# Reordering GpSimd's work in a two-layer linear-attention kernel: roots first, residual additions in between, the x load in mid-step

## The chip, the cores and the metric

The kernel runs on one core of a Trainium2 chip. The metric is device time in microseconds (us). One launch computes all 16 batch rows through two layers. The core's engines run their own instruction streams and meet through semaphores: TensorE (PE), VectorE (DVE), ScalarE (ACT), GpSimd (POOL), and SyncE (SP), which issues most of the transfers.

## The reference

Two layers of conditioned linear attention, one after the other, over x of (16, 512, 512) in float32. Heads are 16 x 32 in the first layer and 8 x 64 in the second. Cut to what matters:

```
def layer(x, emb, mask, ...):
    xn = layernorm(x)                       # over the 512 features
    q, k, v = xn @ Wq + bq, xn @ Wk + bk, xn @ Wv + bv
    k = masked rows -> -inf ; v = masked rows -> 0
    q = softmax(q over a head's features) ; k = softmax(k over the 512 tokens)
    attn = k^T v per head ; y = q attn per head
    scale, shift = split(silu(emb) @ W_emb + b_emb)
    h = layernorm(y) * (1 + scale) + shift
    return x + silu(h) @ W_out + b_out      # the residual and the output bias
x = layer0(x) ; x = layer1(x)
```

## The kernel before

**Units and steps.** A unit is one batch row in one layer: units 0 to 15 are layer 0, units 16 to 31 layer 1, each of 512 tokens as four tiles (t = 0 to 3) of 128 x 512. Step u handles three units at once: the projections of unit u (A in the code), the second half of unit v = u - 1 (Bu), and the normalisation of x of unit u + 1 (N). Every engine walks through the same steps in an order that is written out by hand. Steps 0 to 17 are unrolled, 18 to 29 are a loop of two steps per pass, 30 and 31 are unrolled again, and step 31 also finishes its own unit. Every product is made of three float16 products (high and low halves), so each operand has to be split: ACT rounds to the high half, POOL or DVE subtracts to get the low half.

**PE in a step.** keys(0), attention of v, keys(1), ys(0), keys(2), ys(1), keys(3), ys(2), queries(0), ys(3), then values and queries in turn (v0 q1 v1 q2 v2 q3 v3), then output(0) to output(3) of v. In the trace the attention of a step is L1613, ys is L1633, everything else L1566. A projection of one tile is 12 matmuls of 128x512.

**POOL in a step** (all its tensor_tensor instructions are recorded on the helper line L481): four residual additions `xr = xin + bo` of unit u, which wait for the stores of unit u - 2 because they write the same buffer; x_std(u+1), three small instructions that make 1/std of the next x; y_std(t), two small instructions per tile of y; x_lo(t), the low half of the next x (tile xh); h_lo(t) (hhl); query_norm(t) (qf) and query_lo(t) (qhl); and mask_add (madd) at the end of the step. Its order is in the diff below. After h_lo(0) it is: query_norm(0), query_lo(0), h_lo(1), query_norm(1), query_lo(1), h_lo(2), h_lo(3), query_norm(2), query_lo(2), query_norm(3), query_lo(3), mask_add.

**DVE in a step** after ys(3): film_b(2) (L1152, yh from yh and gb), silu(0) (L1210, yh from th and yh), value low part (L1214), query sum (L1188), query max (L1174), query_part (L1193), query shift (L1183), reciprocal (L1198), silu(1), film_b(3), value low part, k_lo(0) (L1218), and so on; silu(2), silu(3). It ends with output(t) (L1224), which adds the product into xr. In layer 0, between output(2) and output(3), DVE makes all_masked (L1114), which waits for mask_add, and in some steps further work on the weights of layer 1 (at "written2").

**ACT in a step** takes x_norm and x_hi of the next x between the exponentials of the keys; h_hi(2) and h_hi(3) reuse the buffers of h_hi(0) and h_hi(1), and so wait until h_move(0) and h_move(1) have landed.

**SP** issues in one queue, in order: load_x (1 MB, x two units ahead), x_move(t), load_mask, then h_move(0), query_move(0), key_move(0), h_move(1), query_move(1), h_move(2), key_move(1), h_move(3), key_move(2), query_move(2), key_move(3), query_move(3), the film rows, and four stores of 256 KB. Each move is a DMA transpose of a split tile into the layout that PE reads; an instruction of SP that waits holds up all behind it. load_x(u+2) waits for all four residual additions of unit u:

```
                sp.wait_ge(act_xn, n0)
                sp.wait_ge(pool_xr, n0)
```

Of the kernel before, what the change touches and what calls it, by code (L numbers as in the profile page):

```python
# [12 lines left out]
NT, NC, NE = T // P, D // P, E // P  # L13
# [24 lines left out]
def build(nc, x, cond, mask0, mask1, w, vec, out):  # L38

    with ExitStack() as ctx:  # L40
# [212 lines left out]
        def _(sp):  # L253
# [58 lines left out]
            def h_move(v, t):  # L312
                n0 = count(sp, 4 * v + t + 1)
                n1 = count(sp, 4 * v - 3 + t)
                sp.wait_ge(s_rows, 16 * 2)
                sp.wait_ge(pool_hlo, n0)
                if reused(v, 1):
                    sp.wait_ge(pe_o, n1)
                elif t == 0:
                    sp.wait_ge(pe_film, 4)  # L320
                sp.dma_start_transpose(hT[:, :, :, P * t:P * t + P].rearrange("p a k n -> p (a k) n"),
                                       h_parts(v, t).rearrange("p a n -> p (a n)")).then_inc(s_ht[t], 16)
# [13 lines left out]
            def load_x(w, side, L, b):  # L336
                n0 = count(sp, 4 * w - 4)
                n1 = count(sp, 16 * (b + 1))
                sp.wait_ge(s_rows, 16 * 2)
                sp.wait_ge(act_xn, n0)  # L340
                sp.wait_ge(pool_xr, n0)
                if L == 1:
                    for t in range(NT):
                        sp.wait_ge(s_store[t], n1)
                sp.dma_start(xin[side][:, :, :], x_from[L][b]).then_inc(s_x, 16)
# [25 lines left out]
            def moves(u, side, A, Bu, N, N2):  # L371

                v = u - 1
                if Bu is None:
                    for t in range(NT):
                        x_move(1, t, 1)
                    load_x(2, 0, *N2)
                    load_mask(1, *N)
                    key_move(0, 0)
                    key_move(0, 1)  # L380
                    query_move(0, 0)
                    key_move(0, 2)
                    query_move(0, 1)
                    key_move(0, 3)
                    query_move(0, 2)
                    query_move(0, 3)
                    store_film_rows(0)
                    load_film_rows(0, *A)
                    return
                if N2:  # L390
                    load_x(u + 2, side, *N2)
                if N:
                    x_move(u + 1, 0, 1 - side)
                    x_move(u + 1, 1, 1 - side)
                    load_mask(u + 1, *N)
                    x_move(u + 1, 2, 1 - side)
                    x_move(u + 1, 3, 1 - side)
                if final(u):
                    key_move(u, 0)
                    key_move(u, 1)  # L400
                    h_move(v, 0)
                    key_move(u, 2)
                    key_move(u, 3)
                    query_move(u, 0)
                    h_move(v, 1)
                    query_move(u, 1)
                    load_film_rows(u, *A)
                    h_move(v, 2)
                    h_move(v, 3)
                    query_move(u, 2)  # L410
                    query_move(u, 3)
                    return
                if Bu:
                    h_move(v, 0)
                query_move(u, 0)
                key_move(u, 0)
                if Bu:
                    h_move(v, 1)
                query_move(u, 1)
                if Bu:  # L420
                    h_move(v, 2)
                key_move(u, 1)
                if Bu:
                    h_move(v, 3)
                key_move(u, 2)
                query_move(u, 2)
                key_move(u, 3)
                query_move(u, 3)
                load_film_rows(u, *A)
                if Bu:  # L430
                    store(v, 1 - side, *Bu)
# [47 lines left out]
        def _(pool):  # L479
# [39 lines left out]
            def x_lo(w, t):  # L519
                pool.wait_ge(act_xhi, 4 * w + t + 1)  # L520
                tt(x_parts(w, t)[:, LO, :], x_full(w, t), x_parts(w, t)[:, HI, :], ALU.subtract).then_inc(pool_xlo, 1)
# [8 lines left out]
            def step(u, side, A, Bu, N, extra={}):  # L530
# [50 lines left out]
                if A:  # L581
                    pool.wait_ge(s_x, 16 * (u + 1))
                    if A[0] == 1:
                        pool.wait_ge(s_bo, 16 * 2)
                    elif not reused(u, 2):
                        pool.wait_ge(pe_film, 3)
                    for t in range(NT):
                        residual(u, side, t)
                if N:
                    x_std(u + 1)  # L590
                if Bu:
                    y_std(0)
                if A and Bu:
                    value_scales()
                for t in range(NT):
                    if N:
                        x_lo(u + 1, t)
                    if Bu and t < 3:
                        y_std(t + 1)
                if Bu:  # L600
                    h_lo(0)
                if A:
                    query_norm(0)
                    query_lo(0)
# [1171 lines left out]
```

## Time and profile before

| | |
|---|---|
| Three runs | 1620.52 us median (1616.17 to 1620.58) |
| The profiled execution's own time | 1618.59 us |
| Its span, first to last instruction | 1616.4 us |
| PE busy | 1570.9 us (97%) |
| DVE busy | 1362.5 us (84%) |
| POOL busy | 1055.3 us (65%) |
| ACT busy | 815.9 us (50%) |
| Granted TensorE clock | 0.999 of full speed |
| DMA moved | 245.66 MB, mean 152 GB/s |

Busy time is counted once where instructions overlap. The span and what lies around it make the profiled execution's own time: 2.2 us lie outside the span. In rows of a timeline the columns are start in us, length in us, engine, line, operation, output<-input, shape and count; a bracket at the end gives the idle time of the engine just ahead and what ended it. A length counts from the engine's start on the instruction, so it holds any time in which the instruction itself is held up.

### The profile page before, as it was taken

What the parts mean: (1) busy time and instruction counts of PE and PEld (TensorE: products, weight loads), DVE (VectorE), ACT (ScalarE), POOL (GpSimd) and SP (SyncE); (2) the same over time, 40 slices, a digit from 0 to 9 for tenths busy, and PEclk for the clock granted to TensorE, in tenths of its full rate; (3) what the DMA queues carried; (4) which work ended last, traced back from release to release, by engine and by line L of the source; (5) the groups of instructions that cost most, each with busy time, mean ns of one, the idle gap of its engine ahead of it and who ended that gap; (6) DMA issues with size and microseconds to landing.
All of it is one profiled execution on the core that took longest, in us unless ns stands there. A gap on an engine that the chain in (4) does not pass through costs nothing.

```text
span 1616.4 us, 29082 instructions
## 1 busy us (share of the span) xinstructions
PE 1570.9 (97%) x9442; PEld 796.3 (49%) x9442; DVE 1362.5 (84%) x2588; ACT 815.9 (50%) x1460; POOL 1055.3 (65%) x1089
## 2 busy tenths in 40 slices
PE   7899999999999999999999999999999999999998
PEld 3445444555444554455544455455455555545554
DVE  6988787798888889898879887888888888888876
ACT  4664445444454444655546544445555544455532
POOL 3676666567665566667776766666776667667644
PEclk9999999999999999999999999999999999999999
DMA  9546887578765567656768575767666666766556
GB/s 294 113 110 154 206 176 153 117 177 210 146 134 126 144 150 150 134 141 141 160 163 169 112 157 147 159 141 171 137 147 151 156 162 149 149 151 142 122 113 143
DMA packets 598655, 245.66 MB, mean 152 GB/s; under 512 B 544822, under 2 KB 553030, under 8 KB 598556
## 3 DMA queue, kind: packets, MB, share of 16 engines
q1 hardware_dynamic: 591756, 234.98, 64.9%
q10 hardware_dynamic: 6800, 9.44, 1.8%
q8 instruction: 52, 0.85, 0.2%
q14 instruction: 47, 0.39, 0.1%
HBM read 76.44 MB, written 33.69 MB: 68 GB/s over the span
## 4 chain that ended last, share of the span: by engine, by line
PE 64%; DVE 14%; POOL 7%; issue 5%; DMA 5%; SPq 3%; ACT 2%; DVEq 0%; POOLq 0%; ACTq 0%
PE ps L1566 54%; PE ps L1613 4%; PE ps L1633 4%; DVE yh L1152 2%; POOL qf L481 2%; POOL xr L481 1%; POOL qhl L481 1%; DMA hT<-hhl 1%; DMA x_mid<-xr 1%; DVE yh L1210 1%; SPq L309 1%; DVE khl L1218 1%; DVE ybs L1133 1%; PE ps L1538 1%; POOL hhl L481 1%
## 5 line engine op out<-in xcount | busy, mean ns | idle before, releaser
L1566 PE MATMUL ps<-wsp,xT 128*128 128x512 f16 x3072 | 676.9, 379 | 10.6 <-DVE qf L1183 6.0
L1566 PEld LDWEIGHTS ps<-wsp,xT 128*128 128x128 f16 x3072 | 295.8, 98 | 366.4 <-DVE qf L1183 13.8
L1566 PE MATMUL ps<-xT,wsp 128*128 128x512 f16 x1536 | 353.8, 380 | 2.7 <-DMA xT<-khl 2.7
L1566 PE MATMUL ps<-wsp,hT 128*128 128x512 f16 x1536 | 340.3, 379 | 8.1 <-DMA hT<-hhl 7.2
L481 POOL TENSOR_TENSOR xr<-xin,bo 128x512 f32<-128x512 f32 x128 | 159.9, 1281 | 161.0 <-DMA out<-xr 81.4
L481 POOL TENSOR_TENSOR xh<-xh 128x512 f16<-128x512 f32 x126 | 149.6, 1187 | 147.8 <-ACT xh L697 146.9
L1566 PEld LDWEIGHTS ps<-wsp,hT 128*128 128x128 f16 x1536 | 148.5, 98 | 193.9 <-DMA hT<-hhl 18.2
L705 ACT ACTIVATE kf<-kf,nkmax 128x512 f32<-128x512 f32 x128 | 91.6, 716 | 295.1 <-DVE nkmax L1128 295.0
L1566 PEld LDWEIGHTS ps<-xT,wsp 128*128 128x128 f16 x1536 | 146.6, 98 | 163.0 <-issue 5.6
L481 POOL TENSOR_TENSOR qhl<-qf,qhl 128x512 f16<-128x512 f32 x126 | 149.6, 1187 | 95.1 <-ACT qhl L765 95.1
L481 POOL TENSOR_TENSOR qf<-qf,rq 128x512 f32<-128x512 f32 x128 | 181.2, 1415 | 36.8 <-DVE rq L1198 36.8
L481 POOL TENSOR_TENSOR hhl<-yh,hhl 128x512 f16<-128x512 f32 x126 | 169.5, 1353 | 13.0 <-ACT hhl L728 12.9
L765 ACT ACTIVATE qhl<-qf 128x512 f16<-128x512 f32 x126 | 79.5, 631 | 168.1 <-POOL qf L481 168.1
L690 ACT ACTIVATE xh<-xin,xnb,xr_std 128x512 f32<-128x512 f32 x126 | 101.3, 804 | 105.0 <-POOL xnb L517 105.0
L1152 DVE SCALAR_TENSOR_TENSOR yh<-yh,yr_std,gb 128x512 f32<-128x512 f32 x128 | 132.8, 1037 | 21.6 <-POOL yr_std L481 21.5
L710 ACT ACTIVATE qf<-qf,sc 128x512 f32<-128x512 f32 x128 | 91.7, 717 | 96.1 <-DVE qf L1183 92.4
L1128 DVE CUSTOM_DVE_ANT_0 kf<-ps,madd,sc 128x512 f32<-128x512 f32 x128 | 95.6, 747 | 52.1 <-PE ps L1566 41.7
L1224 DVE SCALAR_TENSOR_TENSOR xr<-ps,sc,xr 128x512 f32<-128x512 f32 x128 | 94.6, 742 | 52.7 <-PE ps L1566 52.5
L1210 DVE SCALAR_TENSOR_TENSOR yh<-th,yh 128x512 f32<-128x512 f32 x128 | 119.7, 955 | 0.1
L1633 PE MATMUL ps<-As,qT 128*128 128x128 f16 x1536 | 106.3, 219 | 12.5 <-issue 10.3
L1633 PEld LDWEIGHTS ps<-As,qT 128*128 128x128 f16 x1536 | 95.4, 98 | 43.7 <-issue 15.8
L1214 DVE SCALAR_TENSOR_TENSOR Vs<-ps,vms,Vs 128x512 f16<-128x512 f32 x128 | 94.6, 740 | 25.3 <-ACT Vs L755 25.3
(149 smaller groups left out, 2011.4 us busy)
## 6 DMA issues: line engine op xcount, KB each, us to landing
gb<-film_rows SPq DMA_DIRECT2D x32, 512.0 KB, 4.6
x_mid<-xr SPq DMA_DIRECT2D x64, 256.0 KB, 5.0
xin<-x_mid SPq DMA_DIRECT2D x16, 1024.0 KB, 5.4
out<-xr SPq DMA_DIRECT2D x64, 256.0 KB, 4.5
xin<-in_x SPq DMA_DIRECT2D x15, 1024.0 KB, 5.3
madd<-in_mask_BxS_ik SPq DMA_DIRECT2D x16, 256.0 KB, 3.6
wsp<-in_L_cond_W_emb ACTq DMA_DIRECT2D x4, 1024.0 KB, 5.7
madd<-in_mask_BxSx_fk SPq DMA_DIRECT2D x16, 256.0 KB, 3.4
```

Source lines behind the costliest of these rows:

```text
L481: return nc.gpsimd.tensor_tensor(o, a, b, op)
L690: nc.scalar.activation(x_full(w, t), xin[side][:, t, :], ACT.Identity, bias=xnb[:, 1, t:t + 1], scale=xr_std[:, t:t + 1]).then_inc(act_xn, 1)
L705: nc.scalar.activation(kf[:, c, :], kf[:, c, :], ACT.Exp, bias=nkmax[:, c:c + 1], scale=-1.0, accum_out=ksum[:, c:c + 1]).then_inc(act_ke, 1)
L710: nc.scalar.activation(qf[:, t % 3, :], qf[:, t % 3, :], ACT.Exp, scale=c1(A[0], CQ)).then_inc(act_qe, 1)
L765: nc.scalar.activation(q_parts(u, t)[:, HI, :], qf[:, t % 3, :], ACT.Copy).then_inc(act_qhi, 1)
L1128: nc.vector.tensor_tensor_reduce(out=kf[:, c, :], in0=ps[:, bank(order, "k", c), :], in1=madd[:, :], scale=c1(A[0], CK), scalar=FAR, op0=A ...
L1152: stt(yh[:, t, :], yh[:, t, :], yr_std[:, t:t + 1], gb[:, 1, :], ALU.mult, ALU.add).then_inc(dve_fb, 1)
L1210: stt(yh[:, t, :], th[:, t % 2, :], 1.0, yh[:, t, :], ALU.add, ALU.mult).then_inc(dve_h, 1)
L1214: stt(Vs[:, LO, t, :], ps[:, bank(order, "v", t), :], vms[:, t:t + 1], Vs[:, HI, t, :], ALU.mult, ALU.subtract).then_inc(dve_vlo, 1)
L1224: stt(xr[side][:, t, :], ps[:, YBANK[t], :], c1(Bu[0], CO), xr[side][:, t, :], ALU.mult, ALU.add).then_inc(dve_o, 1)
L1566: last = mm(ps[:, into, :], stationary(a, k), moving(b, k), start=(n == 0), stop=(n == 11))
L1633: last = mm(ps[:, ybank(v, t), P * c:P * c + P], qT[:, a, c, P * t:P * t + P], As[:, b, c, :], start=(n == 0), stop=(n == 2))
```

## The change

POOL no longer makes the four residual additions first. It makes x_std(u+1) and y_std(0) first, and the four additions are spread: after x_lo(1), after y_std(2), after y_std(3), and after h_lo(0). The waits ahead of them (for x, for the output bias) stay at the head of the step. SP issues load_x(u+2) after h_move(0) instead of at the head of the step. The first step (u = 0) and the instructions themselves are as before; only the order is changed, on POOL and on SP.

```diff
@@ SP, moves @@
-                if N2:
-                    load_x(u + 2, side, *N2)
                 if N:
                     x_move(u + 1, 0, 1 - side)
                     x_move(u + 1, 1, 1 - side)
...
                 if Bu:
                     h_move(v, 0)
+                if N2:
+                    load_x(u + 2, side, *N2)
                 query_move(u, 0)
                 key_move(u, 0)
@@ POOL, step @@
-                    for t in range(NT):
-                        residual(u, side, t)
+
                 if N:
                     x_std(u + 1)
                 if Bu:
                     y_std(0)
                 if A and Bu:
                     value_scales()
-                for t in range(NT):
-                    if N:
-                        x_lo(u + 1, t)
-                    if Bu and t < 3:
-                        y_std(t + 1)
-                if Bu:
-                    h_lo(0)
+                if N:
+                    x_lo(u + 1, 0)
+                y_std(1)
+                if N:
+                    x_lo(u + 1, 1)
+                if A:
+                    residual(u, side, 0)
+                y_std(2)
+                if A:
+                    residual(u, side, 1)
+                if N:
+                    x_lo(u + 1, 2)
+                y_std(3)
+                if A:
+                    residual(u, side, 2)
+                if N:
+                    x_lo(u + 1, 3)
+                h_lo(0)
+                if A:
+                    residual(u, side, 3)
                 if A:
                     query_norm(0)
                     query_lo(0)
```

## Rows read from the trace of the kernel before

**Rows 1.** The page, part 1: busy time of PE, DVE and POOL.

```profile
PE 1570.9 (97%) x9442; PEld 796.3 (49%) x9442; DVE 1362.5 (84%) x2588; ACT 815.9 (50%) x1460; POOL 1055.3 (65%) x1089
```

**Rows 2.** Windows, PE: stretch, its length, PE busy, clock, DMA share, GB/s.

```profile
1048.30:1547.40 499.10, 499.10 (x3029) 1.00 0.67 149
```

**Rows 3.** Waits of PE, whole run: waited for, us in total, times, longest.

```profile
PE ps L1633 <- issue: 10.3, 11, 2.2
PE ps L1566 <- DMA hT<-hhl: 7.2, 9, 1.8
PE ps L1566 <- DVE qf L1183: 6.0, 10, 1.5
PE ps L1566 <- DVE Vs L1214: 2.5, 3, 0.8
```

**Rows 4.** Timeline, POOL, head of step 22 (its attention starts at 1126.02).

```profile
1129.54 4.95 POOL L481 TENSOR_TENSOR xr<-xin,bo 128x512 f32<-128x512 f32 x4 [5.43 <-DMA out<-xr]
```

**Rows 5.** Timeline, DVE, POOL and PE, steps 16, 17 and 19.

```profile
850.55 0.75 DVE L1152 SCALAR_TENSOR_TENSOR yh<-yh,yr_std,gb 128x512 f32<-128x512 f32 x1 [5.03 <-POOL yr_std L481]
...
856.77 2.76 PE L1566 MATMUL ps<-wsp,xT 128*128 128x512 f16 x12 [1.47 <-DVE qf L1183]
...
902.03 0.75 DVE L1152 SCALAR_TENSOR_TENSOR yh<-yh,yr_std,gb 128x512 f32<-128x512 f32 x1 [4.15 <-POOL yr_std L481]
...
1024.50 5.49 PE L1566 MATMUL ps<-wsp,hT 128*128 128x512 f16 x24 [1.16 <-DMA hT<-hhl]
```

**Rows 6.** One line's durations over 1048 to 1547: ns min/median/max, first and last start.

```profile
L1152 DVE SCALAR_TENSOR_TENSOR yh<-yh,yr_std,gb x43: 741/943/1720, 1047.3 to 1524.5; 128x512 f32<-128x512 f32 x43
L1214 DVE SCALAR_TENSOR_TENSOR Vs<-ps,vms,Vs x44: 733/739/747, 1053.3 to 1539.9; 128x512 f16<-128x512 f32 x44
L481 POOL TENSOR_TENSOR xr<-xin,bo x40: 1259/1269/1284, 1083.3 to 1507.6; 128x512 f32<-128x512 f32 x40
```

**Rows 7.** Timeline, POOL and DVE, middle of step 22.

```profile
1148.57 1.16 POOL L481 TENSOR_TENSOR hhl<-yh,hhl 128x512 f16<-128x512 f32 x1
1149.69 1.49 POOL L481 TENSOR_TENSOR qf<-qf,rq 128x512 f32<-128x512 f32 x1
...
1149.26 1.01 DVE L1210 SCALAR_TENSOR_TENSOR yh<-th,yh 128x512 f32<-128x512 f32 x1
1150.20 1.52 DVE L1152 SCALAR_TENSOR_TENSOR yh<-yh,yr_std,gb 128x512 f32<-128x512 f32 x1
...
1155.73 1.38 POOL L481 TENSOR_TENSOR qf<-qf,rq 128x512 f32<-128x512 f32 x1 [1.09 <-DVE rq L1198]
```

**Rows 8.** Timeline, SP, step 11, key_move(0) and h_move(1).

```profile
621.76 1.28 SPq L299 DMA_TRANSPOSE Ks<-khl  x1
623.14 1.27 SPq L321 DMA_TRANSPOSE hT<-hhl  x1
```

**Rows 9.** Timeline, ACT and POOL, step 11: h_hi(3), h_lo(2) with h_lo(3).

```profile
626.69 0.62 ACT L728 ACTIVATE hhl<-yh 128x512 f16<-128x512 f32 x1
...
626.28 2.72 POOL L481 TENSOR_TENSOR hhl<-yh,hhl 128x512 f16<-128x512 f32 x2
```

**Rows 10.** Timeline, DVE and PE, end of step 11 into step 12.

```profile
637.76 0.69 DVE L1114 TENSOR_REDUCE nan<-madd 128x1 f32<-128x512 f32 x1 [1.78 <-POOL madd L502]
...
638.55 2.27 DVE L983 TENSOR_REDUCE kam<-wsp 128x4 f32<-128x2048 f32 x1
...
646.73 0.83 PE L1633 MATMUL ps<-As,qT 128*128 128x128 f16 x12 [0.87 <-issue]
```

**Rows 11.** Timeline, SP and PE, outputs of step 22.

```profile
1159.87 10.52 PE L1566 MATMUL ps<-wsp,hT 128*128 128x512 f16 x48
...
1160.58 1.24 SPq L321 DMA_TRANSPOSE hT<-hhl  x1
...
1163.48 1.24 SPq L321 DMA_TRANSPOSE hT<-hhl  x1
```

**Rows 12.** Transfers of one tile, 1048 to 1547: us from issue to landing.

```profile
DMA to landing us min/median/max: 3.1/3.3/4.1
```

## The prediction

> **What bounds the kernel now.** I read the page's busy times first: PE is busy 97% of the span, DVE 84%, POOL 65% [rows 1]. So only what PE waits for can be won, and the next question is when it waits. Windows of PE answer it: from 1048 to 1547 us, which are the steps 20 to 30, it is busy for 499.1 of 499.1 us [rows 2]. A step there lasts 46.8 us, all of it matmuls. Nothing can be gained in these steps, only lost. All waits of PE over the run [rows 3] are then few, and I sorted them by step on the timeline: for the low halves of h after their transposes (hT, 7.2 us), for DVE to free a PSUM bank after queries (qf, 6.0) or values (Vs, 2.5), and 10.3 us called "issue", which are waits ahead of ys(0).
>
> The "issue" waits stand almost wholly in layer 0 (8.3 us of them at the heads of steps 6 and 9 to 14). DVE's row at the end of step 11 tells why [rows 10]: all_masked waits 1.78 us for POOL's mask_add, then comes the weight work of that step (2.27 us), only then output(3) and the start of the next step, and PE waits 0.87 us ahead of the next ys(0). So in seven steps the end of POOL's step is on the path that sets the time.
>
> The bank and hT waits cluster elsewhere. In steps 16 and 17, film_b(0) on DVE waits 5.03 and 4.15 us for y_std(0), because POOL comes late to its step (it waits for the new output bias, or still splits the last weight) and then makes four additions ahead of it [rows 5]. PE pays 1.47 us for it ahead of query 1 of step 16, and smaller waits after. In step 19 the stores of the other buffer land late, POOL waits for them, and PE waits 1.16 us for h at output(2) [rows 5].
>
> **What the change does at the head of a step.** In an ordinary step the four additions take 4.95 us and POOL first waits 5.43 us for the store [rows 4]. With x_std and y_std first, both stand some 4 us earlier. In an ordinary step nobody waits for them (DVE waits for y_std once between 1048 and 1547 us, for 0.4 us), so this is worth nothing there. It is worth something where POOL is late. The waits of PE that follow such a head are, summed from the timeline: step 1: 1.64 us, step 3: 0.82, step 16: 3.62, step 17: 2.52, step 19: 1.43; together 10.0 us in fifteen waits, the largest of them in [rows 5]. All five heads are brought forward by 4.95 us, more than any of these waits is long, so I take the whole 10.0. The most that there could be is 12.7 (with the remaining hT waits of steps 2, 7, 14 and 15, which do not follow a late y_std(0)), the least 0.
>
> **What the additions cost where they go.** An addition lasts 1.27 us wherever DVE reads PSUM beside it [rows 6]. But the middle of the step is another neighbourhood. film_b (L1152, two operands in SBUF) lasts between 0.74 and 1.72 us, median 0.94, while value low (L1214), of the same kind and size but with one operand in PSUM, is always 0.73 to 0.75 [rows 6]. The timeline shows the mechanism: silu(1) starts at 1149.26 and ends with 1.01 us at 1150.27, 0.54 after h_lo(0) has ended; POOL's query_norm(0), begun at 1149.69, ends 0.91 after that, at 1151.18; and film_b(3), begun at 1150.20, ends 0.54 after that, at 1151.72 [rows 7]. They take turns, each held up for as long as the other works.
>
> The Trainium skill, SBUF — State Buffer, section "Who interferes with whom", says it as a rule: a DVE instruction with two SBUF inputs and a GpSimd instruction that reads SBUF exclude each other for a whole instruction, and the order of issue decides who is blocked. By that rule the additions, now beside DVE work that reads PSUM, are moved to where they cost both engines; the rows above agree.
>
> The first two additions fall beside query max, query shift and statistics from PSUM and cost nothing; x_lo(2) and y_std(3) behind them have idle time ahead (ACT releases x_lo). The third falls beside film_b(2) and silu(0). If silu(0) comes first it costs nothing, if not DVE loses up to 1.27 us, part of which the later x_lo(3) would have taken from it anyway. I take 0.3.
>
> The fourth stands between h_lo(0) and query_norm(0), where POOL has no idle time [rows 7]. It must take its turn after silu(1) (1.27 us), and film_b(3) then slips in ahead of query_norm(0) (0.54). So query_norm(0) and query_lo(0) end 1.8 us later, with the 0.3 from above 2.1.
>
> Who is queued behind: on SP query_move(0) waits for query_lo(0), and key_move(0) and h_move(1) follow back to back, at 1.4 us each [rows 8]. So h_move(1) is issued 2.1 us later too. It lands 3.3 us after its issue [rows 12], before at 626.4, and h_hi(3) on ACT, which waits for that landing, started at 626.69 [rows 9]: slack 0.25, so h_hi(3) is 1.85 later. It ends at 629.2 instead of 627.3; h_lo(3) follows and ends at about 630.4, where h_lo(2) and h_lo(3) ended at 629.0 before [rows 9]: 1.4 us. With what DVE's turns add, query_norm(2) and all of POOL's rest, mask_add last, are 1.5 us late. Bounds: 0, if idle times of POOL take it all up; 3.6, if both late additions cost an addition and a turn (2 x 1.81) and nothing is taken up.
>
> In layer 0 that lateness reaches ys(0) in full in the seven steps whose DVE has weight work after all_masked: 7 x 1.5 = 10.5 us (0 to 25). In the other steps of layer 0 DVE has 2.27 us less to do there, against 0.9 us of wait, which covers 1.4: nothing.
>
> In layer 1 mask_add delays nobody, but the outputs do. In step 22 output(0) starts at 1159.87, and each output lasts 10.52 / 4 = 2.63 us, so output(3) begins at about 1167.7. h_move(3) is issued at 1163.48 and lands at 1166.8 [rows 11, 12]: slack 0.9. For h_move(2) it is 1165.1 against 1163.9: slack 1.2. POOL's idle 1.09 us ahead of query_norm(1) [rows 7] takes up part of the 2.1, but DVE's own lateness moves the reciprocal that ends it, so between 1.0 and 2.1 arrive at h_lo(2); I take 1.3. Then output(3) waits 0.4 us in each of the 13 steps 18 to 30: 5.2 us (0 to 13 x 1.2 = 16).
>
> **What the moved load does.** It is issued about 25 us into a step instead of 9, and lands 5.4 us later (the page's part on issues). The first reader is DVE at the head of the next step, 45 us in: 14 us to spare. It stood between the x moves, and now stands between h_move(0) and query_move(0). SP waits there for the fourth addition, which ends before query_lo(0) anyway. The 1 MB occupies the transfers at a time when they are not full; only if it held h_move(1) back would it cost. I put it at nothing, with up to 1 us a step as its bound, since h_move(1)'s slack is 0.25.
>
> **The sum**, against the profiled execution's own 1618.6 us: - 10.0 + 10.5 + 5.2 = + 5.7, so 1624.3. That execution lies 1.9 below the median of the runs; against the median it is 1626.
>
> **The rivals.**
> - *The head is all that counts* (ends on the other side). The turns between POOL and DVE fall so that silu(0) comes before the third addition, and the freed time at the head (x_hi(2) no longer waits behind the load, film_b(1) meets no x_lo) makes DVE about 0.5 us earlier in mid-step. Then lateness at mask_add is under 0.5 us and h has its slack: - 10.0 + 7 x 0.3 = - 8, 1612. It decides from a lateness at mask_add below 0.6 us. For it: POOL has 1.09 us idle ahead of query_norm(1). Against it: SP's back-to-back moves, which have none. Chance 0.20.
> - *Nothing to be seen*: the late heads gain only part, since the steps that follow them have the new mid-step too, and mid-step costs as little. Within 3 us of before, 1620. Chance 0.17.
> - *PE waits in every step of layer 1*: lateness at h_lo(2) of 2.1 us instead of 1.3 gives 1.2 us a step at output(3), 13 x 1.2 = 15.6, and layer 0 pays 2 us in seven steps: - 10 + 14 + 15.6 = + 20, 1640. DVE's turns decide it. Chance 0.15.
> - *The load holds h_move(1) back*, 0.5 us in every step on top of the forecast: + 5.7 + 7 x 0.5 + 13 x 0.3 = + 13, 1634. For it: transfers are busy for two thirds of the time [rows 2]; against: h's landing varies only between 3.1 and 4.1 us [rows 12]. Chance 0.08.
>
> **How the numbers follow.** The forecast has 0.40; its own range is + 1 to + 12, 1621 to 1633. All cases together: the first rival reaches down to 1612, and 1640 leaves out half of the third, so 1612 to 1638 holds about 8 in 10. 0.3% (4.9 us) is about what a measurement of this kernel can tell from no change. Faster by more than that: 0.20, the first rival. Within: 0.17 of the second and 0.15 of the forecast, 0.32. Slower: 0.25 + 0.15 + 0.08 = 0.48.
>
> **What would show it.** Right: film_b(0) no longer waits in steps 16 and 17, and PE's bank waits there are gone; query_lo(0) stands about 2 us later after its attention; all_masked waits for madd some 3.3 us instead of 1.8, and the "issue" waits ahead of ys(0) grow from 8.3 to about 19 us; in 1048 to 1547 PE shows hT waits of 0.4 us a step. Wrong: if "issue" waits stay as they are, POOL has taken up its lateness, and the kernel is faster; if PE waits for qf or Vs in layer 1, DVE and not the h chain is what the additions hit.

## The result and the profile after

The kernel became slower: 1644.35 us median of 4 runs (1641.98 to 1646.36) against 1619.3 (1616.17 to 1620.58, 4 runs) before, ratio 1.0149, 95% interval 1.0129 to 1.0169. The forecast was 1626 with a range up to 1638: the direction was right, the size was not. The profiled execution has a span of 1640.1 us against 1616.4.

Line numbers of VectorE, TensorE and ScalarE are 12 higher than before (film_b L1164, all_masked L1126, silu L1222, ys L1645, projections L1578, attention L1625, h_hi L740). First the page's part 1 and the waits of PE over the whole run, which answer to [rows 1, 3].

```profile
PE 1579.7 (96%) x9442; PEld 799.2 (49%) x9442; DVE 1371.5 (84%) x2588; ACT 822.5 (50%) x1460; POOL 1060.9 (65%) x1089
```

```profile
PE ps L1645 <- issue: 20.4, 13, 3.2
PE ps L1578 <- DMA hT<-hhl: 16.0, 17, 4.5
PE ps L1578 <- DVE qf L1195: 2.0, 2, 1.3
```

The waits for banks are gone, as expected (qf 2.0), but the waits ahead of ys and for hT have grown by 10.1 and 8.8 us. PE's busy time has grown too, by 8.8 us, with the same 9442 matmuls: that was in no term of the forecast.

Then the waits of ACT and DVE that stand behind these (waited for: us in total, times, longest). Before they were 7.7, 32.0 and 21.5 us.

```profile
ACT hhl L740 <- DMA hT<-hhl: 34.4, 20, 4.0
DVE nan L1126 <- POOL madd L502: 45.2, 14, 4.0
DVE yh L1164 <- POOL yr_std L481: 1.1, 2, 0.9
```

The last line is the gain: film_b no longer waits for y_std. The first is the surprise: ScalarE's h_hi waits for the landing of hT.

Where it went by steps. I took the start of each step's attention from the timeline and added up the steps that behave alike; the same for every kernel of this study (us, one profiled execution each; the start itself, 80 to 87 us, differs between executions of like kernels and is no effect of an edit).

| kernel | step 1 | steps 2-15 | steps 16-19 | steps 20-30 | step 31 |
|---|---|---|---|---|---|
| before | 50.4 | 701.4 | 198.2 | 514.8 | 37.0 |
| after | 47.4 | 727.6 | 192.5 | 517.7 | 39.6 |
| load_mid | 50.4 | 730.8 | 198.9 | 515.0 | 37.0 |
| load_mid_small | 50.4 | 708.1 | 197.8 | 514.8 | 37.0 |
| small_load | 47.4 | 714.3 | 191.5 | 517.4 | 39.6 |
| r3_early | 48.2 | 733.0 | 193.0 | 515.6 | 40.1 |
| load_after_h1 | 51.9 | 725.3 | 204.2 | 533.3 | 39.6 |
| load_act | 48.0 | 742.3 | 192.6 | 517.9 | 39.6 |
| load_spread | 47.9 | 728.4 | 194.3 | 526.4 | 39.6 |
| load_last | 47.4 | 767.8 | 214.5 | 583.9 | 39.6 |
| heads_only | 51.7 | 736.7 | 207.2 | 541.1 | 37.3 |
| both_early | 48.5 | 703.8 | 191.2 | 514.8 | 39.1 |
| both_early_last | 48.5 | 705.3 | 192.6 | 514.8 | 37.0 |
| load_ahead_x2 | 48.7 | 702.3 | 191.2 | 514.8 | 37.0 |

After against before: the late heads gain 3.0 + 5.7 = 8.7 us, layer 1's loop loses 2.9, the last step 2.6, and steps 2 to 15 lose 26.2. The puzzle is the 26.2.

What happens there shows best in step 15. SP's timeline of after (start, us, what):

```profile
833.69 0.38 SPq L345 DMA_DIRECT2D xin<-x_mid  x1
836.98 1.34 SPq L309 DMA_TRANSPOSE qT<-qhl  x1
838.42 4.11 SPq L299 DMA_TRANSPOSE Ks<-khl  x1
842.63 1.25 SPq L321 DMA_TRANSPOSE hT<-hhl  x1
```

The load is issued at 833.69. query_move(0) behind it is issued in the usual time, but key_move(0) takes 4.11 us to issue, where an undisturbed one takes 1.28 [rows 8], and h_move(1) is queued behind it. I call this a hold. The same step of the kernel before has a small one already, behind a 1 MB load of a weight that ScalarE issues:

```profile
815.03 0.38 ACTq L888 DMA_DIRECT2D wsp<-in_L_cond_W_out  x1
818.20 1.87 SPq L299 DMA_TRANSPOSE Ks<-khl  x1
```

So the moved load makes the issue 2.24 us longer in this step. The transfers' own rows (us from issue to landing) show why:

```profile
qT<-qhl SPq DMA_TRANSPOSE x1, 6.7
Ks<-khl SPq DMA_TRANSPOSE x1, 6.2
hT<-hhl SPq DMA_TRANSPOSE x1, 3.2
```

The two transposes issued while the load is under way land after 6.7 and 6.2 us; h_move(1), issued behind them, lands after 3.2 like those of before [rows 12]. The chain that ended last, of the same stretch (start, us, what), holds both parts of the change:

```profile
830.29 1.60 POOL hhl L481
831.89 1.68 POOL xr L481
833.56 1.46 POOL qf L481
...
838.42 4.11 SPq L299
...
842.63 3.22 DMA hT<-hhl
...
845.90 11.86 PE ps L1578 x48
```

The fourth addition stands in it with 1.68 us, the hold with 4.11 - 1.28 = 2.83, of which 0.59 were there before. Against its attention, key_move(0) is issued 2.2 us later than before (34.3 against 32.1), and h_move(1) 4.4 us later (38.5 against 34.1). PE and ACT wait for that landing:

```profile
845.90 9.27 PE L1578 MATMUL ps<-wsp,hT 128*128 128x512 f16 x36 [4.46 <-DMA hT<-hhl]
845.93 0.63 ACT L740 ACTIVATE hhl<-yh 128x512 f16<-128x512 f32 x1 [3.64 <-DMA hT<-hhl]
```

In step 11, which the forecast had used as its example, it is milder: key_move(0) takes 2.65 us, and all_masked waits 3.31 us for POOL where it was 1.78 [rows 10].

```profile
649.62 0.69 DVE L1126 TENSOR_REDUCE nan<-madd 128x1 f32<-128x512 f32 x1 [3.31 <-POOL madd L502]
```

The hold is not in every step. How long key_move(0) takes to issue, from SP's timeline (us; load_mid and small_load are told below; in steps 2, 3, 4, 6 and 15 ScalarE issues a 1 MB load of a weight 3.1 to 3.2 us ahead of it in before):

| step | 2 | 3 | 4 | 5 | 6 | 7 | 8 | 9 | 10 | 11 | 12 | 13 | 14 | 15 |
|---|---|---|---|---|---|---|---|---|---|---|---|---|---|---|
| before | 2.23 | 2.43 | 2.49 | 2.23 | 2.10 | 1.28 | 1.36 | 1.25 | 1.27 | 1.28 | 1.28 | 1.28 | 1.28 | 1.87 |
| after | 4.31 | 4.04 | 3.87 | 1.84 | 4.80 | 1.28 | 2.16 | 1.25 | 1.27 | 2.65 | 1.28 | 1.28 | 2.23 | 4.11 |
| load_mid | 4.02 | 3.77 | 3.16 | 4.25 | 4.91 | 2.49 | 3.76 | 2.16 | 2.69 | 3.08 | 2.28 | 2.80 | 3.43 | 4.15 |
| small_load | 3.01 | 3.03 | 2.69 | 1.28 | 3.25 | 1.28 | 1.27 | 1.24 | 1.26 | 1.28 | 1.28 | 1.28 | 1.28 | 2.36 |

It is longest where a weight is under way too, and in five steps of after (7, 9, 10, 12, 13) there is none: query_move(0) comes 3.0 to 3.7 us behind the load there, and the load lands after 5.2 to 5.6. Where it is held with no weight near (8, 11, 14), the load itself lands late, after 6.3 to 7.1.

PE's grown busy time is the clock. Windows of PE (stretch, length, PE busy, granted clock, DMA share, GB/s) and a row inside the first of them:

```profile
340.00:360.00 20.00, 16.88 (x132) 0.91 0.48 150
840.00:860.00 20.00, 15.54 (x99) 0.91 1.01 215
```

```profile
347.57 1.44 PE L1645 MATMUL ps<-As,qT 128*128 128x128 f16 x12 [3.12 <-issue]
658.60 0.83 PE L1645 MATMUL ps<-As,qT 128*128 128x128 f16 x12 [2.40 <-issue]
```

Twelve such matmuls take 0.83 us; here, right after a wait of 3.12 us, they take 1.44, and the granted clock is 0.50, the 1.2 GHz level. There are five such places (at 347, 500, 708, 760 and 845 us), after waits of 1.97 to 4.46 us. Each 20-us window around one has a mean clock of 0.91, which is 1.8 us of full clock lost; five make 9.0 us, and 8.8 were measured. The length of the wait alone does not decide it: after waits of 1.99, 2.08 and 2.40 us (at 217, 556 and 658 us, the last in the second row) the windows have clock 1.00. The same windows of before at 340 and 840 us have clock 1.00.

### The profile page after: what moved, and what is told of

Read it like the earlier page. It is cut to its first block, busy times and chain, and to the rows that moved or that the text cites. A ratio compares the mean times of both kernels' runs of the same rounds, so it can differ in the third digit from the quotient of the medians.

```text
span 1640.1 us, 29082 instructions
## 1 busy us (share of the span) xinstructions
PE 1579.7 (96%) x9442; PEld 799.2 (49%) x9442; DVE 1371.5 (84%) x2588; ACT 822.5 (50%) x1460; POOL 1060.9 (65%) x1089
## 4 chain that ended last, share of the span: by engine, by line
PE 28%; DVE 10%; issue 4%; DMA 3%; POOL 2%; SPq 2%; ACT 1%; DVEq 0%; ACTq 0%; POOLq 0%
PE ps L1578 24%; PE ps L1625 3%; DMA hT<-hhl 2%; PE ps L1645 2%; DVE yh L1164 2%; DVE yh L1222 2%; POOL qf L481 1%; DVE ybs L1145 1%; DVE khl L1230 1%; DVE rq L1200 1%; SPq L299 1%; SPq L309 1%; DVE nqmax L1186 1%; DVE Vs L1226 1%; POOL qhl L481 1%
## 5 line engine op out<-in xcount | busy, mean ns | idle before, releaser
L1578 PE MATMUL ps<-wsp,xT 128*128 128x512 f16 x3072 | 674.7, 379 | 4.7 <-DVE qf L1195 2.0
L1578 PEld LDWEIGHTS ps<-wsp,xT 128*128 128x128 f16 x3072 | 297.0, 98 | 357.0 <-DVE qf L1195 6.5
L1578 PE MATMUL ps<-wsp,hT 128*128 128x512 f16 x1536 | 344.2, 380 | 16.8 <-DMA hT<-hhl 16.0
L1578 PE MATMUL ps<-xT,wsp 128*128 128x512 f16 x1536 | 358.2, 384 | 2.1 <-DMA xT<-khl 2.1
L1578 PEld LDWEIGHTS ps<-wsp,hT 128*128 128x128 f16 x1536 | 147.1, 98 | 208.0 <-DMA hT<-hhl 37.3
L1578 PEld LDWEIGHTS ps<-xT,wsp 128*128 128x128 f16 x1536 | 147.9, 99 | 165.3 <-issue 10.4
L481 POOL TENSOR_TENSOR qhl<-qf,qhl 128x512 f16<-128x512 f32 x126 | 154.7, 1228 | 95.0 <-ACT qhl L777 95.0
L481 POOL TENSOR_TENSOR qf<-qf,rq 128x512 f32<-128x512 f32 x128 | 173.0, 1351 | 28.2 <-DVE rq L1210 28.2
L481 POOL TENSOR_TENSOR hhl<-yh,hhl 128x512 f16<-128x512 f32 x126 | 161.3, 1282 | 39.7 <-ACT hhl L740 39.5
L481 POOL TENSOR_TENSOR xr<-xin,bo 128x512 f32<-128x512 f32 x128 | 179.7, 1405 | 3.9 <-DMA bo<-in_L_cond_film_out_b 3.9
L481 POOL TENSOR_TENSOR xr_std<-xvar,mhalf 128x4 f32<-128x4 f32 x32 | 33.3, 1041 | 208.9 <-issue 103.4
L1222 DVE SCALAR_TENSOR_TENSOR yh<-th,yh 128x512 f32<-128x512 f32 x128 | 153.7, 1220 | 0.1
L1645 PE MATMUL ps<-As,qT 128*128 128x128 f16 x1536 | 108.1, 221 | 24.0 <-issue 20.4
L1164 DVE SCALAR_TENSOR_TENSOR yh<-yh,yr_std,gb 128x512 f32<-128x512 f32 x128 | 124.9, 976 | 1.1 <-POOL yr_std L481 1.1
L1645 PEld LDWEIGHTS ps<-As,qT 128*128 128x128 f16 x1536 | 96.8, 99 | 55.9 <-issue 27.8
```

The costliest lines, as they stand in the source:

```text
L481: return nc.gpsimd.tensor_tensor(o, a, b, op)
L1164: stt(yh[:, t, :], yh[:, t, :], yr_std[:, t:t + 1], gb[:, 1, :], ALU.mult, ALU.add).then_inc(dve_fb, 1)
L1222: stt(yh[:, t, :], th[:, t % 2, :], 1.0, yh[:, t, :], ALU.add, ALU.mult).then_inc(dve_h, 1)
L1578: last = mm(ps[:, into, :], stationary(a, k), moving(b, k), start=(n == 0), stop=(n == 11))
L1645: last = mm(ps[:, ybank(v, t), P * c:P * c + P], qT[:, a, c, P * t:P * t + P], As[:, b, c, :], start=(n == 0), stop=(n == 2))
```

## The experiments

Two theories at the start: L, the moved load holds up the transposes behind it; A, the additions in mid-step are what costs. Ratios are against the runs of the kernel before on the same chips (medians 1619.55, 1620.31 and 1621.01 us in the three groups).

**load_mid.** Before, with the load alone moved:

```diff
 in moves(), SP:
-    load_x(u + 2, side, *N2)      # ahead of x_move(0)
     ...
     h_move(v, 0)
+    load_x(u + 2, side, *N2)
     query_move(u, 0)
```

> The order of GpSimd as in the kernel before; only the 1 MB load of x two units ahead moves from the head of the step to behind h_move(0). Theory L (the load holds the transposes behind it): in the changed kernel key_move(0), issued some 4 us behind the load, took up to 4.8 us to be issued where it took 1.3 before, and h_move(1) is queued behind it. So this alone makes the kernel slower, by 8 to 18 us, with waits of PE for hT in layer 0 and several heads of steps with longer waits. Theory A (the additions in mid-step do it): within 3 us of the kernel before. If both are needed to use up the slack of h_move(1), the result lies between, + 3 to + 8.

Measured 1648.91 us (1640.72 to 1653.85), ratio 1.0158, 1.012 to 1.0195. The load alone reproduces the whole loss, more than either theory had given it: steps 2 to 15 last 29.4 us longer, with no head gained. ACT waits 64.1 us for hT in h_hi where before had 7.7. Yet steps 20 to 30 lose nothing, although key_move(0) is held there too. SP of load_mid in the step whose attention starts at 1160.39, and from issue to landing the load and the transpose next behind it (query_move(0), issued at 1187.48):

```profile
1186.39 0.41 SPq L345 DMA_DIRECT2D xin<-x_mid  x1
...
1188.91 3.23 SPq L299 DMA_TRANSPOSE Ks<-khl  x1
1192.42 1.24 SPq L321 DMA_TRANSPOSE hT<-hhl  x1
...
1198.32 1.24 SPq L321 DMA_TRANSPOSE hT<-hhl  x1
```

```profile
xin<-x_mid SPq DMA_DIRECT2D x1, 1024.0 KB, 5.9
qT<-qhl SPq DMA_TRANSPOSE x1, 5.8
```

The load lands at 1186.39 + 5.9 = 1192.3. The issue of key_move(0) ends at 1192.14, and query_move(0) lands at 1193.3. So it is in all of the steps 20 to 29 of after, load_mid, load_after_h1 and r3_early: the issue of the second transpose ends 0.08 to 0.27 us ahead of the load's landing, and the first lands 1.06 to 1.21 us after that. The hold ends with the load.

h_move(1) comes 32.03 us into the step where before it was 30.06 (1156.08 - 1126.02), but h_move(3) 37.93 against 37.46 [rows 11]: SP's idle gaps take most of the 2 us up, and the 0.9 us of slack that h_move(3) has covers the rest; PE has no wait for hT in these steps, and mask_add delays nobody there. All its 20.6 us of such waits lie in the other steps, and in layer 0 the lateness also goes on from h_hi(3) to mask_add: in step 11 of load_mid all_masked waits 2.66 us for it, before 1.78 [rows 10].

**load_after_h1.** After, with the load one move of h further on: `load_x(u + 2, ...)` from behind `h_move(v, 0)` to behind `h_move(v, 1)`.

> The changed kernel with the load one place later, behind h_move(1) instead of h_move(0). Theory L: h_move(1) is issued right after key_move(0), about 1.4 us after it begins, so h_hi(3), h_lo(3) and mask_add lose only the 1 to 1.5 us that the additions cost: 1622 to 1630. The load may then hold query_move(1) and h_move(2), which have about 1.2 us of slack: if so it comes out near the changed kernel and PE waits for hT at output(2). Theory A: no better than the changed kernel, 1640 to 1648.

Measured 1672.41 us, ratio 1.0328, 1.0294 to 1.0363: worse, and above the range of either theory. The rows show the same hold, one place on. SP and PE of this kernel in layer 1:

```profile
1193.09 0.41 SPq L345 DMA_DIRECT2D xin<-x_mid  x1
1194.25 1.24 SPq L309 DMA_TRANSPOSE qT<-qhl  x1
1195.75 3.03 SPq L321 DMA_TRANSPOSE hT<-hhl  x1
...
1200.88 4.38 PE L1578 MATMUL ps<-wsp,hT 128*128 128x512 f16 x18 [1.54 <-DMA hT<-hhl]
```

Again the first transpose behind the load issues in 1.24 us and the second in 3.03; now the second is h_move(2), and PE waits 14.2 us for hT over steps 20 to 30; steps 20 to 29 last 48.5 to 48.9 us each, where they lasted 46.8. So it matters which transposes are issued while the load is under way.

**r3_early.** After, with the fourth addition ahead of x_lo(3), right behind the third, and the load where after has it:

```diff
     residual(u, side, 2)
+    residual(u, side, 3)
     x_lo(u + 1, 3)
     h_lo(0)
-    residual(u, side, 3)
```

> The changed kernel with the fourth addition ahead of x_lo(3), next to the third, so that nothing stands between h_lo(0) and query_norm(0). The load stays behind h_move(0). Theory A: query_lo(0) is 1.5 to 2 us earlier than in the changed kernel, mask_add too, the heads of steps 1, 16, 17 and 19 keep their gain: 1610 to 1622. Theory L: the load is issued about 1 us earlier but the transposes behind it are held as before; 1630 to 1642. If the two additions in a row push silu(0) and x_lo(3) back, h_lo(0) is late and the gain is small under both.

Measured 1647.96 us, ratio 1.0164, 1.0137 to 1.0192: no recovery, and above both ranges: as long as the load stays in mid-step, the place of the fourth addition is not what costs in layer 0. It is most of the small one in layer 1: steps 20 to 30 lose 0.8 us in place of 2.9.

**both_early.** After, with the additions nearer to the head (behind x_std, x_lo(1), y_std(2) and y_std(3)) and the load back among the moves of x, ahead of x_move(3):

```diff
     x_std(u + 1); residual(u, side, 0); y_std(0); ...
     x_lo(u + 1, 1); residual(u, side, 1); y_std(2); residual(u, side, 2)
     x_lo(u + 1, 2); y_std(3); residual(u, side, 3); x_lo(u + 1, 3); h_lo(0)
 SP:
+    load_x(u + 2, side, *N2)
     x_move(u + 1, 3, 1 - side)
```

> All four additions ahead of x_lo(3), one each behind x_std, x_lo(1), y_std(2) and y_std(3), and the load ahead of x_move(3), some 5 us before h_move(0). Both theories expect the loss to be gone and the gain at the late heads to stay: 1608 to 1616, faster than the kernel before by 3 to 11 us. If it is not faster than before, the gain at the heads is not what the trace made it out to be.

Measured 1614.92 us (1611.32 to 1618.4, 10 runs), ratio 0.9966, 0.9948 to 0.9984: faster than before. Steps 2 to 15 are within 2.5 us of before and the heads keep 1.9 + 7.0 us. Roots first and additions in mid-step are fine with the load this early. The hold is not gone, it has moved to where it costs little: in steps 20 to 29 h_move(0), the second transpose behind the load, takes 2.0 to 2.5 us to issue, and these steps are as short as before. With after's own places for the additions the load can't come so early: x_hi(2), ahead of x_lo(2), waits for x_move(0), and the load waits for additions that stand behind x_lo(2) and h_lo(0).

**Is it the queue?** If the load blocks SP's queue, another queue frees the transposes. load_act is after with the same load issued by ScalarE:

```diff
 SP:
-    load_x(u + 2, side, *N2)
 ScalarE, behind q_hi(0):
+    act.wait_ge(act_xn, n0); act.wait_ge(pool_xr, n0); ...
+    act.dma_start(xin[side], x_from[L][b]).then_inc(s_x, 16)
```

> The changed kernel with the 1 MB load issued from ScalarE's queue of DMAs (behind q_hi(0)) and no longer from SyncE's. Theory Q (the load stands ahead of the transposes in SyncE's own queue and the queue takes only one or two more transposes until it is through): the issue of key_move(0) falls back to about 1.3 us and the loss of layer 0 goes: 1612 to 1624. Rival E (the load's packets share the 16 DMA engines with the transposes, whichever queue it came from): transposes still land late, 1638 to 1650.

Measured 1655.64 us, ratio 1.0205, 1.0183 to 1.0227. Theory Q falls. ScalarE's queue and SP's in step 11:

```profile
643.18 0.37 ACTq L886 DMA_DIRECT2D xin<-in_x  x1
```

```profile
645.04 1.23 SPq L309 DMA_TRANSPOSE qT<-qhl  x1
646.38 2.53 SPq L299 DMA_TRANSPOSE Ks<-khl  x1
649.00 1.25 SPq L321 DMA_TRANSPOSE hT<-hhl  x1
```

The second transpose after the load is held just the same (2.53 us; 4.90 in step 15, where the two land after 7.9 and 7.5 us), though SP's queue holds no load. The kernel before says the same in its steps with a weight load from ScalarE's queue (1.87 to 2.49 us). The transfers share something behind the queues. The time is above the range of rival E; query_move(0) comes 1.9 us behind the load here in most steps and 3.0 to 3.3 in after, so that more of the load is still to come. The Trainium skill, DMA: Bandwidth & Descriptors, section "Issuing engines are not separate DMA queues", says that DMAs started by any engine run on the same 16 DMA engines and interleave; by that rule the move to another queue saves nothing but issue time, and this run agrees.

**Is it the bytes?** small_load is after, and load_mid_small is load_mid, with the load cut to one of its four tiles. Both leave three quarters of the input of later units out.

```diff
-    sp.dma_start(xin[side][:, :, :], x_from[L][b]).then_inc(s_x, 16)
+    sp.dma_start(xin[side][:, 0, :], x_from[L][b][:, 0, :]).then_inc(s_x, 16)
```

> The changed kernel with the load cut to the first of the four tiles of a unit (256 KB in place of 1 MB; the other three tiles keep the rows of earlier units, so part of the input is left out), in the same place of SyncE's queue, ahead of query_move(0) and key_move(0). Theories Q and E (it is the size of what stands ahead): the hold at key_move(0) falls from up to 4.8 us to under 1 us above its usual 1.28, and the time to 1612 to 1624. Rival P (its place alone, any DMA of another kind between the transposes, costs): stays above 1635.

> The kernel before with only the load moved behind h_move(0), and that load cut to the first tile of a unit (256 KB in place of 1 MB; part of the input is left out). GpSimd's order is that of before. Theory E (while 1 MB of the load is on its way the transposes behind it land at 6 to 8 us in place of 3.2 and the issue of the second one is held): what is left is a quarter of the bytes, so most of the 29 us that the load alone cost goes: 1619 to 1628. Rival P (the place alone, and what the later load changes elsewhere): stays above 1635.

Measured 1629.46 us (1621.27 to 1632.97, 10 runs), ratio 1.0057, 1.0041 to 1.0073, 5.5 us above the expected range, and 1623.82 us, ratio 1.001, 0.9994 to 1.0025, within it. SP of small_load in step 11: the load is in its place, the hold is gone.

```profile
619.76 1.80 SPq L345 DMA_DIRECT2D xin<-in_x  x1
...
624.09 1.28 SPq L299 DMA_TRANSPOSE Ks<-khl  x1
```

It is gone wherever no weight is loaded. In steps 2, 3, 4, 6 and 15 it stays at 2.36 to 3.25 us, with the small load landed before query_move(0) is issued (2.6 to 2.9 us behind its issue, against 3.0 to 3.3): what is left there belongs to the weight.

The four kernels make a square in steps 2 to 15. With the block of additions, the full load in mid-step costs 730.8 - 708.1 = 22.7 us over the small one; with the additions in mid-step 727.6 - 714.3 = 13.3. The additions cost 714.3 - 708.1 = 6.2 us with the small load, and with the full one nothing more (- 3.2). The small load itself, with the block, costs 708.1 - 701.4 = 6.7 us. These are single executions, and those profiled are not typical ones (load_mid's is the slowest of 4, load_mid_small's the slowest of 10, small_load's the second fastest of 10). The medians of the runs, each against its own group of before and less the differences of the table's other columns, give 25.2 and 14.6 us for the load, and about 10 and 0 for the additions. The load's part is clear of this spread, and so is that the additions cost less beside the full load; whether they cost 6 or 10 us by themselves is not.

Why less together: in load_mid query_move(0) is issued 1.5 to 2.1 us behind the load, in after 3.0 to 3.7 in all steps but 14, since the additions have made it late. More of the load is through by then, and the table above shows the holds of after shorter in most steps.

**load_spread.** After, with the 1 MB in four pieces of one tile each, behind h_move(0), key_move(0), h_move(2) and h_move(3).

> The changed kernel with the same 1 MB loaded in four pieces of 256 KB, behind h_move(0), key_move(0), h_move(2) and h_move(3). Theory E by the size of one transfer (256 KB alone ahead left the issue of key_move(0) near its usual length in layer 1 and at 2.4 us at worst in layer 0): 1622 to 1635. Rival B (the bytes count, wherever they lie among the transposes of h and q): 1640 to 1655.

Measured 1656.99 us, ratio 1.0221, 1.0192 to 1.025: rival B, 2 us above its range. In layer 1 no transpose is held any more, but SP and PE there show the other price (in steps 2 and 3, beside a weight, key_move(0) still takes 3.36 and 4.03 us):

```profile
1189.80 0.33 SPq L346 DMA_DIRECT2D xin<-x_mid  x1
1190.30 1.23 SPq L299 DMA_TRANSPOSE Ks<-khl  x1
...
1193.47 0.33 SPq L346 DMA_DIRECT2D xin<-x_mid  x1
...
1194.94 2.76 PE L1585 MATMUL ps<-wsp,hT 128*128 128x512 f16 x12 [0.66 <-DMA hT<-hhl]
```

Each piece takes a place in a row of moves that SP issues back to back, 0.5 us in layer 1 and 0.6 in layer 0 (0.52 and the gap), and steps 20 to 29 last 47.8 to 48.0 us each. How much of the loss in layer 0 is this and how much the bytes is not told apart.

**load_last.** After, with the load behind query_move(3), the last transpose of the step.

> The changed kernel with the load behind query_move(3), the last transpose of the step. Theories Q and E both: nothing that TensorE waits for soon stands behind it, the loss of layer 0 goes and the shorter heads stay: 1610 to 1620 (1619.6 less 10 at the heads, plus 2.6 in the last step, plus up to 5). Theory A (the additions in mid-step cost the loss): stays at 1640 to 1650.

Measured 1771.4 us, ratio 1.0922: the worst of all, and by neither theory. I had missed who reads x first, DVE's statistics at the head of the next step:

```profile
1218.72 0.41 SPq L345 DMA_DIRECT2D xin<-x_mid  x1
1224.21 1.29 DVE L1103 BATCH_NORM_STATS2 xbs<-xin 128x6 f32<-128x512 f32 x2 [6.18 <-DMA xin<-x_mid]
...
1228.85 1.46 PE L1645 MATMUL ps<-As,qT 128*128 128x128 f16 x12 [3.75 <-DVE As L1173]
```

As_lo stands behind the statistics on DVE, so PE waits 3.75 us ahead of ys and then runs at the lower clock (1.46 for 0.83). The load has an end as well as a beginning to its window.

**heads_only.** Before, with x_std and y_std(0) ahead of the block of additions, and nothing else.

> The kernel before with one edit: the roots of x and of y's first tile go ahead of the block of the four additions on GpSimd; the block stays whole and the load stays ahead of the transposes of x. Theory H (the heads of steps 1 and 16 to 19 are where the reordering gains, by 10 us; the rest of the change only costs): 1608 to 1613. Rival (the gain needs the additions in mid-step, since the block of 5 us now stands ahead of x_lo(0) in every step): 1619 to 1630.

Measured 1691.61 us, ratio 1.0445, 1.0423 to 1.0466: the rival, and far above its range. SP's wait at the load in layer 1, over the run:

```profile
SPq L344 <- POOL xr L481: 191.9, 16, 15.5
```

Before it was 118.0. The block of 5.4 us now stands behind the roots, SP stands at the load until it is through, and x_move(0) is queued behind: ACT waits 146.5 us in x_hi for landings of xT, where it was 27.6. With roots first the additions have to leave the head, and with them the load.

**both_early_last and load_ahead_x2.** The first is both_early with the block back in the last step alone; the second moves the fourth addition ahead of x_lo(2) and the load ahead of x_move(2) besides.

```diff
+    if A and final(u):
+        for t in range(NT):
+            residual(u, side, t)      # last step: block, mid-step ones left out
     ...
     y_std(2); residual(u, side, 2)
+    residual(u, side, 3)
     x_lo(u + 1, 2); y_std(3); x_lo(u + 1, 3); h_lo(0)
 SP:
+    load_x(u + 2, side, *N2)
     x_move(u + 1, 2, 1 - side)
```

> The version with the additions behind x_std, x_lo(1), y_std(2) and y_std(3) and the load ahead of x_move(3), with one more edit: in the last step of all the four additions are one block at the head again. The last step (attention to final attention) took 36.99 us with the block and 39.07 to 40.14 us with the additions in mid-step, so this takes it back to 37.0 and the time from 1614.9 to about 1612.5 (1610 to 1615). Rival: the last step is longer for another reason, 1615.

> As the one above, but with all four additions done ahead of x_lo(2) and the load ahead of x_move(2). Theory E: the load now lies among the transposes of x only and ends ahead of h_move(0), so no transpose of h is held: PE's waits for hT stay at or under the 7.8 us of the version with the load ahead of x_move(3): 1608 to 1613. Rival D (the additions, packed closer behind the roots, take the port from VectorE and hold x_lo(2) back, while x_move(2) now waits for the load's go): 1614 to 1625.

Measured 1616.45 us (1612.85 to 1619.91, 12 runs), ratio 0.9969, 0.9957 to 0.9982, and 1611.86 us (1610.15 to 1613.88, 6 runs), ratio 0.9941, 0.9922 to 0.996. The last step does go back to 37.0 us, but by its median, which misses its range, the first is not faster than both_early (0.9966): a gain of 2 us is too small to show in these runs. The second is the fastest kernel of the study. Its SP in step 11, its waits of PE, and its additions on POOL (x128, busy us, mean ns of one):

```profile
608.00 0.39 SPq L345 DMA_DIRECT2D xin<-in_x  x1
609.09 4.54 SPq L289 DMA_TRANSPOSE xT<-xh  x2
613.73 1.26 SPq L321 DMA_TRANSPOSE hT<-hhl  x1
```

```profile
PE ps L1650 <- issue: 10.7, 9, 1.9
PE ps L1583 <- DMA hT<-hhl: 5.3, 10, 1.8
```

```profile
L483 POOL TENSOR_TENSOR xr<-xin,bo 128x512 f32<-128x512 f32 x128 | 163.2, 1286 | 11.7 <-DMA out<-xr 5.3 <-DMA bo<-in_L_cond_film_out_b 4.1
```

The load is through before h_move(0); the transposes held now are those of x, which have the time. Its PE is busy 1570.0 us, and the windows at 490 and 840 us have clock 1.00. An addition has a mean of 1286 ns, against 1405 in after and 1281 before: in steps 20 to 29 all four last 1.27 us here, beside DVE reading PSUM, while in after the third lasts 1.62, beside film_b(2) and silu(0), whose operands are in SBUF. That is what the rule in the Trainium skill, SBUF — State Buffer, section "Who interferes with whom", makes of it, and the trace agrees.

## Why the prediction was wrong

- **The bound and where to look** held: steps 20 to 30 could only lose, heads and the end of mask_add were the places.
- **The head of a step**: forecast 10.0 us won (0.82 of them in step 3), measured 8.7 in steps 1 and 16 to 19; film_b's waits for y_std went from 21.5 to 1.1 us.
- **The additions in mid-step**: the path was right. The fourth addition is in the chain (1.68 us), all_masked waits 3.31 us in step 11 (forecast 3.3), and the waits ahead of ys grew by 10.1 (forecast 10.7). But that these sizes agree is in part luck, since the held key_move(0) feeds the same waits: without additions (load_mid) all_masked waits 2.66 us, without the full load (small_load) 2.89, and there the waits ahead of ys grew by 6.3. In layer 0 the additions alone cost between 6 and 10 us, where 10.5 was forecast, and in steps 20 to 30 2.6, where 5.2 was forecast for 18 to 30. In steps 20 to 29 it is the third addition that takes a turn with DVE (1.62 us; its delay was put at 0.3) and the fourth that takes none (1.27), the other way round than forecast.
- **"What the moved load does"** is the step that failed. I put it at nothing, with up to 1 us a step as its bound. Alone it costs 29.4 us in the 14 steps 2 to 15 (load_mid), 2.1 a step; 22.7 of them, 1.6 a step, go when it is cut to a quarter. That is above the bound, and it would have needed to be in the sum, not in a rival of 0.08. The reason I gave against it, that h's landing varies only between 3.1 and 4.1 us [rows 12], was true and did not bear on it: in an ordinary step of before, no transpose of h, q or k was issued while the load of x was under way. What suffers are the two transposes next behind the load, and h_move(1) through the issue of the second. I had even written that h_move(1)'s slack is 0.25 us: a hold of up to 3.5 us (step 6) against that slack is a cost and not a bound. The warning stood in the trace of before: in steps 2, 3, 4, 6 and 15 key_move(0) takes 1.87 to 2.49 us behind a 1 MB load of a weight, where it takes 1.28 in step 11, the one that I had looked at.
- **Left out of the sum**: the clock. Five waits of 1.97 to 4.46 us were each followed by a stretch at the 1.2 GHz level, 8.8 us of busy time in all, while three of 1.99 to 2.40 us were not. A forecast that only adds waits misses this where they grow as these did.
- **Left out of the sum**: the last step, 2.6 us. both_early_last and load_ahead_x2, with the block there, have it back at 37.0, so the additions in mid-step are its cause; what they delay in it was not looked into.
- Of the rivals, "the load holds h_move(1) back" named the step that suffers and priced it at 7.4 us, a third of 22.7; it put half of that in layer 1, where load_mid loses 0.2.

What stays open: the hold ends as the load lands, but why the first transpose behind a load is mostly issued at once and the second not is explained by no run; whether the additions alone cost 6 or 10 us; and the split of load_spread's loss.

## What to carry to other kernels

What a large load costs depends on its neighbours: moving the same 1 MB from the head of the steps to their middle cost 29 us. Before you move one, ask which small transfers will be issued in the 5 or 6 us in which it is under way, and who waits for them with how much slack. Another engine's queue doesn't help; another time does. Look through all the steps of the trace for a place where such neighbours meet already, and not at one step only. And when TensorE's waits grow, look at the granted clock behind each of them before you add up the waits.

## What the runs showed of the hardware

- A transpose with nothing large ahead of it takes 1.2 to 1.3 us to issue and lands after 3.0 to 3.4 in most cases. Behind a 1 MB load that is still under way, the first one mostly issues normally and the second is held. In steps 20 to 29 of four kernels the first lands after 3.9 to 6.2 us, the second takes 1.3 to 3.6 us to issue, and its issue ends 0.08 to 0.27 us ahead of the load's landing: the sooner behind the load, the longer the hold.
- With a second 1 MB transfer, of a weight, in the same stretch, it is longer: up to 4.80 us in after and 4.91 in load_mid, where the first transpose is held as well (3.58 us in step 4) and lands after up to 9.6. The weight alone gives 1.87 to 2.49 us (before).
- Cut to 256 KB and issued 2.4 to 3.7 us ahead (small_load), the load of x holds nothing in steps without a weight (1.24 to 1.28 us in layer 0).
- The same hold appears when the load comes from ScalarE's queue (1.9 to 5.2 us in layer 0).
- The granted clock fell to 0.50 around single waits of 1.97 to 4.46 us of an otherwise busy TensorE, and each such place cost about 1.8 us of full clock; after waits of 1.99, 2.08 and 2.40 us of the same execution it did not fall.
